# Graph network kernel: three engine programs of the edge-and-dense stage, loops against written-out steps

### What is the reference?

```python
xm = x @ W_n2m
e = edge_attr @ W_edge
q = (xm @ W_q + b_q).reshape(n, H, C)
k = (xm @ W_k + b_k).reshape(n, H, C)
v = (xm @ W_v + b_v).reshape(n, H, C)
ee = (e @ W_e).reshape(-1, H, C)
alpha = jnp.sum(q[dst] * (k[src] + ee), axis=-1) / jnp.sqrt(jnp.float32(C))
alpha = _segment_softmax(alpha, dst, n)
out = jax.ops.segment_sum((v[src] + ee) * alpha[..., None], dst, num_segments=n).reshape(n, H * C)
x_r = xm @ W_skip + b_skip
beta = jax.nn.sigmoid(jnp.concatenate([out, x_r, out - x_r], axis=-1) @ W_beta)
x = _layernorm(x + (beta * x_r + (1.0 - beta) * out) @ W_m2n)
# second layer
agg = jax.ops.segment_sum((x @ w2)[src] * edge_weight[:, None], dst, num_segments=n)
x = _layernorm(x + jax.nn.relu(x @ w1 + agg + b))
```

### What was edited?

`all_steps` calls the same step function as `run_steps`, but with Python integers for every step, so each step of the three programs becomes instructions of its own. Where the step index was a register, addresses (`bass.ds(k, 1)`, the rows of a group) and the counts of waits and the branch at the loop's end were computed on the engine; now they are constants. The instructions on data, their order, the waits and the transfers are the same.

```diff
+def all_steps(n, lag, step):
+
+    for k in range(n + lag):
         step(k, k % U, k // U)
...
-            run_steps(sp, T, 0, step_a)
+            all_steps(T, 0, step_a)
...
-            run_steps(act, T, 4, step_a)
+            all_steps(T, 4, step_a)
...
-            run_steps(dve, T, 2, step_a)
+            all_steps(T, 2, step_a)
```

More of the change, by code:

```diff
@@ L59, in run_steps @@
     for k in range(whole * U, n + lag):
+        step(k, k % U, k // U)
+def all_steps(n, lag, step):
+    for k in range(n + lag):
         step(k, k % U, k // U)
```

### What did one profiled run look like?

One profiled execution on the slowest core, in us unless ns is written; L12 is line 12 of the kernel. 1 busy time (PEld: TensorE's weight loads), 2 busy tenths in 40 slices (PEclk: granted clock), 3 DMA queues, 4 the chain that ended last, 5 costly groups with the idle time before them and its releaser, 6 DMA issues.

```text
span 1673.4 us, 35748 instructions
## 1 busy us (share of the span) xinstructions
PE 1171.5 (70%) x8398; PEld 1026.1 (61%) x8398; DVE 1322.0 (79%) x4873; ACT 1228.9 (73%) x4224; POOL 1031.3 (62%) x1182
## 2 busy tenths in 40 slices
PE   0677777776767777402999999778888786767660
PEld 0566666666666666301888888666666666767550
DVE  2577777777777777798999999799999998766661
ACT  0688888888888888600899999899999995333230
POOL 0655555555555555100576666688888884777776
PEclk9999999999999999755999999999999998988995
DMA  4788888888888898690455555699999993333321
GB/s 144 240 291 289 286 291 286 288 290 284 293 289 279 288 294 281 236 291 22 132 186 179 179 181 180 213 304 293 289 291 293 286 284 112 108 96 97 95 89 38
DMA packets 210063, 371.55 MB, mean 222 GB/s; under 512 B 36724, under 2 KB 67805, under 8 KB 208919
## 3 DMA queue, kind: packets, MB, share of 16 engines
q1 hardware_dynamic: 120822, 200.52, 39.0%
q10 hardware_dynamic: 57739, 108.12, 17.1%
q0 software_dynamic: 31360, 61.17, 12.6%
HBM read 231.39 MB, written 161.37 MB: 235 GB/s over the span
## 4 chain that ended last, share of the span: by engine, by line
ACT 29%; PE 18%; DVE 14%; issue 14%; POOL 12%; DMA 7%; ACTq 5%; SPq 1%; DVEq 0%; POOLq 0%
POOL out_z L505 12%; ACT scan_buf L708 9%; ACT hout L708 9%; PE pd L584 5%; PE pd L585 5%; ACTq L269 3%; DVE stats L951 3%; ACT em L669 3%; DMA scan_buf<-in_xT 3%; DVE hpre L1131 3%; PE pk L607 2%; ACT scan_buf L787 2%; DMA out_z<-hout 2%; ACT lv L740 2%; DVE val L1046 2%
## 5 line engine op out<-in xcount | busy, mean ns | idle before, releaser
L457 POOL DMA_INDIRECT ring_a<-in_x,gidx x196 | 184.9, 943 | 247.0 <-PE pt L545 203.1
L951 DVE BATCH_NORM_STATS2 stats<-hpre 128x6 f32<-128x256 f32 x882 | 333.5, 419 | 0.1
L708 ACT ACTIVATE hout<-hpre,nb,rs 128x128 f32<-128x128 f32 x686 | 292.4, 481 | 4.8 <-DVE hout L961 4.2
L708 ACT ACTIVATE scan_buf<-hpre,nb,rs 128x128 f32<-128x128 f32 x686 | 291.9, 480 | 1.2 <-DVE scan_buf L961 0.7
L989 DVE SCALAR_TENSOR_TENSOR hpre<-pd,beta,xg 128x128 f32<-128x128 f32 x784 | 220.8, 344 | 25.3
L533 PE MATMUL pk<-b_kvq,pair 128*128 128x192 f32 x392 | 116.0, 378 | 166.9 <-ACT big L727 166.7
L554 PE MATMUL pd<-w_sx,scan_buf 128*128 128x129 f32 x1568 | 229.1, 275 | 0.0
L460 POOL DMA_INDIRECT ring_b<-in_x,gidx x196 | 184.8, 943 | 60.6 <-issue 60.6
L490 POOL DMA_INDIRECT big<-h_tab,gidx x196 | 193.5, 987 | 35.1 <-POOL big L496 29.9
L607 PEld LDWEIGHTS pk<-w_sb,scan_buf 128*128 128x128 f32 x1568 | 207.9, 193 | 6.8
L554 PEld LDWEIGHTS pd<-w_sx,scan_buf 128*128 128x128 f32 x1568 | 207.3, 192 | 4.3
(11 more groups left out here) (192 smaller groups left out, 3334.2 us busy)
## 6 DMA issues: line engine op xcount, KB each, us to landing
xg<-in_x SPq DMA_DIRECT2D x196, 256.0 KB, 5.1
scan_buf<-in_xT SPq DMA_DIRECT2D x196, 256.0 KB, 5.1
val<-h_tab SPq DMA_DIRECT2D x139, 256.0 KB, 4.7
h_tab<-hout ACTq DMA_DIRECT2D x98, 256.0 KB
h_tab<-scan_buf ACTq DMA_DIRECT2D x98, 256.0 KB
out_z<-hout ACTq DMA_DIRECT2D x98, 256.0 KB
out_z<-scan_buf ACTq DMA_DIRECT2D x98, 256.0 KB
h_two<-h_tab SPq DMA_DIRECT2D x57, 256.0 KB, 8.7
```

Of the source, the lines that this page charges most:

```text
L457: gp.indirect_dma_start(out=ring_a[:, u, :], out_offset=None, in_=x[:, :], in_offset=bass.IndirectOffsetOnAxis(ap=gidx[:, k, 0:1], axis=0))\
L708: ins = act.activation(hout[ju][:, i * D:(i + 1) * D], hpre[:, ju, i * D:(i + 1) * D], ACT.Identity, bias=nb_of(ju, i), scale=rs_of(ju, i))
L951: ins = dve.bn_stats(stats[:, ju, i, :, :].rearrange("p j s -> p (j s)"), two)
```

### How long did it take before?

| | before |
|---|---|
| time, median of 3 (lowest to highest) | 1676.58 us (1674.78 to 1677.46) |
| profiled execution: its time, its span | 1675.0 us, 1673.4 us |
| busy over the span: TensorE, VectorE, ScalarE, GpSimd | 70%, 79%, 73%, 62% |
| mean granted TensorE clock | 0.944 |
| HBM traffic | 371.55 MB in packets, mean 222 GB/s |

### What was expected?

ScalarE was taken to bound the stage: 188 steps at 0.35 us give at most 66 us, cut by DMA at 95% to 45 us. Taking 46 us, it predicted 1630 us, range 1612 to 1655.

### Did it help?

New time over old: 0.9699, so faster.

| | before | after |
|---|---|---|
| time, median (lowest to highest) | 1675.39 us (1673.33 to 1678.87, 10 runs) | 1625.23 us (1617.22 to 1630.84, 9 runs) |
| ratio, 95% interval | | 0.9699 (0.9679 to 0.9719) |
| profiled execution: its time, its span | 1675.0 us, 1673.4 us | 1623.62 us, 1622.0 us |
| ScalarE busy, share of the span | 73% | 75% |
| instructions in the trace | 35748 | 32777 |

The account below looks back on a forecast made before the run.

Parts of the forecast that it names:

- ScalarE bounds the stage and the gap is its own: Changed stage, 500 to 600 us: ScalarE busy 89.23 of 100 us; 0.32 us a step ahead of L722 is issue.
- The gap is register work and a branch, and the written-out tail shows the step to come: Ahead of L722: computed offsets, wait values and each fourth step's branch; the stage's already written-out last steps take 2.93 us, looped 3.28.
- The gain stops short of 66 us: Over 188 changed steps at most 0.35 us each, 66 us, could come; 46 us was taken.
- Because the DMA engines can hold 95%: Loop transfers hold 88% of DMA; 2.93 us would need 99%; at 95% the step is 3.04 us, gain 45 us.
- SyncE and VectorE do not enter the sum: In the changed stage the gain was summed from ScalarE's step and the DMA share, with no term for other engines' loops.
- The way to end slower, code fetched through full queues: Fetching three more straight-line engines' code stalls ScalarE 0.4 us a step against 0.35 saved: 9 us more, 1686 us; slower 0.03.

### Why was the prediction right on the time and wrong on half of its reasons?

The forecast was 1630 us, between 1612 and 1655; measured were 1625.23 us, 50 us less than before, where 46 were expected. That the size fits so well is in part luck, as two of its grounds did not hold.

**The main cause.** The kernel is faster because two engines of the edge-and-dense stage stopped spending time on their own control flow, and both were needed. ScalarE, which bounds the stage, lost a gap of 0.32 us a step (56.9 us over 177 steps), and its median step went from 3.27 to 2.91 us; of the rest its busy time gave a little, 2.93 us a step before and 2.90 after. SyncE, written out, asks for an even step's transposed rows 0.73 us behind the edge features instead of 1.11, and with that most of them arrive in time for the shorter step. With ScalarE's program written out alone the kernel took 1668.26 us, with ScalarE's and SyncE's 1624.60 us, with VectorE's and SyncE's alone 1673.54 us; the kernel before took 1675 to 1677 us beside them.

**ScalarE bounds the stage and the gap is its own: right.** After the change nothing was left of the gap, ScalarE was 95.5 to 98.1% busy from 100 to 600 us, and with its loop kept and the rest written out 48.9 us of gap stayed in 500 us.

**The gap is register work and a branch, and the written-out tail shows the step to come: right.** The last steps of the stage, written out before too, took 2.93 us; the median step after was 2.91. With ScalarE in a loop of two iterations of 92 steps, where addresses and counts come from registers but the branches of every fourth step are gone, the gap ahead of the copy of v was still 0.21 to 0.22 us in ordinary steps. The branches were worth some 13 us, the registers some 35. Two kernels in which hardly a load was late ran at 1607.27 and 1609.41 us, below the 1612 us that the forecast gave for ScalarE bounding alone: the tail's 2.93 us was a little long for a step.

**The gain stops short of 66 us: right in size. Because the DMA engines can hold 95%: wrong.** This is one step that failed, a right sum on a wrong ground. What the forecast expected to see did come: ScalarE waited 8.8 us in 500 us for matmuls that waited for a load. The share did settle at 95 to 96% (316 GB/s over 100 to 600 us), but that isn't a limit. With ScalarE alone written out and SyncE's wait and load for the edge features moved behind its row loads, the share was 97% at 324 GB/s, ScalarE waited for nobody and the kernel took 1607.27 us. What fell short was the time given to each even step's rows, or it was the burst of five loads in which they were asked for; that run changed both and doesn't part them. SyncE runs its loads in order, so those rows stood behind the edge features' wait for a k, v and q product, which TensorE does only some two steps before it wants them: from issue to first use they had a median of 5.7 us before and 5.5 us after. A load takes about as long: the profile's page of the kernel before gives 5.1 us as the median to landing, and the chain of waits has single ones of 6.1 to 6.7 us. A step shorter by 0.36 us takes 2 x 0.36 = 0.72 us from that lead, and SyncE's earlier issue gives 0.38 back: an estimate from the medians, as the measured lead also holds the wait of each late load. With the edge load moved behind, the lead was 7.0 us. Less traffic helped too: with half of each group's rows left out (279 GB/s over 100 to 600 us) the lead was 5.2 us, the load was late once in 500 us, and the kernel took 1609.41 us.

**SyncE and VectorE do not enter the sum: wrong for SyncE.** All three loops were treated as if only ScalarE's counted. The view that warned of it was there, TensorE's wait for the transposed rows from 100 to 700 us before the change (total us, times, longest us):

```profile
PE pd L551 <- DMA scan_buf<-in_xT: 12.0, 20, 1.4
```

It did little harm then, as ScalarE waited only 1.1 us for TensorE in that stretch. With ScalarE alone written out that wait was 50.1 us in 500 us, 34 of 160 steps were more than half a us above the median of 2.91, and 9 us were gained (13 by the ratio) instead of 50. For VectorE the omission was right: kept in its loop it changed nothing (1624.60 against 1625.23 us).

**The way to end slower, code fetched through full queues: it did not come.** The profile's page counts 115 packets on one instruction queue instead of 71, and from 100 to 600 us ScalarE has no gap that waits for nothing but the next instruction. A loop showed the other direction: in ScalarE's loop of 92 steps the one branch back stood 4.85 us. The Trainium skill, page "Runtime: NRT & Kernel Launch", section "Instruction fetch mechanics", says that straight code is prefetched and that a taken branch to outside the engine's small window has to fetch the target first. These numbers agree: 0.28 us a branch for a loop of four steps, 4.6 us more than an ordinary gap for one of 92. That the 4.6 us are such a fetch is not shown by itself.

**What stays open.** Whether the longer lead or the even spacing of the loads freed the kernel of 1607.27 us is not known. SyncE's part of the 50 us goes with an even step's rows asked for 0.4 us earlier and an odd step's 0.5 us earlier; a kernel that shifts them by that much alone wasn't tried, so this mechanism is argued from the traces; that SyncE's program makes the difference is shown (1668.26 against 1624.60 us). How the 4 us of VectorE and SyncE alone divide wasn't tried either.

### What carries over to other kernels?

When the bounding engine is about to get faster, look at the waits that it now hides: a load that is late today by less than the bounding engine's gap costs next to nothing and can take most of the gain tomorrow, as here with ScalarE alone written out. Work out the lead of each load, from what its issue stands behind in its queue's program to its first use, in steps, and compare it with the time to landing. Here a load moved behind its neighbours in program order was worth more (1607 us with SyncE and VectorE still looping) than writing those two out (1625 us). The program to write out first is that of the engine that bounds the stage; an engine with slack may keep its loop as long as nothing that it issues is then late.

### What did the runs show of the hardware?

- A late load could cost more than the wait itself: in the kernel with ScalarE alone written out TensorE's granted clock fell to half behind such a wait (0.50 in each half us from 511.0 to 513.0 us), four matmuls took 0.98 us instead of 0.61, and ScalarE's next gate waited 1.74 us although the rows were only 1.19 us late. Busy us by stretch of that kernel; the column before the last two is the clock:

```profile
504.00:510.00 6.00, 4.23 (x33) 3.59 (x30) 5.05 (x24) 5.87 (x23) 3.77 (x5) 1.00 0.96 288
510.00:513.00 3.00, 2.23 (x11) 2.17 (x12) 1.51 (x7) 1.26 (x7) 1.74 (x2) 0.66 0.90 306
```

  0.66 is a mean of the two levels of 2.4 and 1.2 GHz. TensorE had waited 1.19 us for the rows just before. From 100 to 600 us the mean was 0.95 in that kernel and 0.99 in the kernel after.
- The 16 DMA engines held 97% and 324 GB/s for 500 us on loads, stores and gathers together, with all five engines running.
- A branch back over 92 steps stood ScalarE 4.85 us, one over four steps 0.55 us. Steps without a branch had a gap of 0.21 to 0.22 us in the long loop and of 0.21 to 0.31 us in the short one, and none at all written out.
- Loads that SyncE issues one behind the other start mostly 0.52 to 0.58 us apart in its loop, and mostly 0.35 to 0.53 us apart with constant addresses.
